# Cross-attention and FFN: order of the transposes behind the scores, first queries in quarters, centred rows into FFN

### What does this kernel compute?

```python
def attend(text, features, Wq, bq, Wk, bk):
    Q = einsum('btx,dx->btd', text, Wq) + bq
    K = einsum('bpx,dx->bpd', features, Wk) + bk
    attn = softmax(einsum('btd,bpd->btp', Q, K) * D ** -0.5)
    return einsum('btp,bpd->btd', attn, features)

x = x + attend(layernorm(x), ctx, Wq, bq, Wk, bk)          # x [32, 56, 512], ctx [32, 1500, 512]
x = x + einsum('bsi,io->bso', layernorm(x), sign) * softplus(scale)
```

### What does the change do?

- The split of the scores is gone: all 16 blocks run, then the transposes of y, the queries, FFN, and behind FFN the transposes of x of the next but one step into `bank_c` (steps 0 and 1 still transpose the next step's x behind the scores). Its statistics and normalisation on VectorE, its load and ScalarE's copy move accordingly; 11 instead of 10 blocks are turned ahead.
- The first queries come in four quarters, each with its own bank, bias addition and spread; scores of step 0 wait for a quarter at a time. The first keys are turned in fewer, larger pieces from block 6 on.
- Biases and scale are loaded straight into columns by DMA; the matmuls that brought them there are gone, and 14 warming matmuls stand in one piece before the weights.
- The signs go to `x1`, `x1n` and `probsT`, and no longer to `keys1`, and are split in quarters; all of the keys of step 1 are loaded without waiting for them. In step 0 the spread of the next queries comes behind the copies of the probabilities.
- `x1n` holds centred rows (`x1` minus its mean). GpSimd multiplies the inverse deviation by the softplus, and `finish` applies the product.
- The last FFN is done in quarters (transposes, high and low parts) and in two halves of columns, each added and stored on its own.

```diff
--- before.py
+++ after.py
+AHEAD = 11
+EARLY = 6
 LOW = -1e30
...
-        signs = keys[1][:, 1, KT_N - C:KT_N, :]
...
+        signs = [x1, x1n] + [probsT[:, 6 * i:6 * i + 6, :].rearrange("p k r -> p (k r)")[:, 0:D] for i in range(2)]
...
-                if not is_first(p):
+                if is_first(p):
+                    sp.wait_ge(xn_ready, 2)
+                    load_x(2, x_norm, x_norm_loaded)
+                else:
                     sp.wait_ge(result_ready, p)
                     store(p - 1)
+                if not (is_first(p) or is_last(p, 2)):
+                    sp.wait_ge(xn_ready, p + 3)
+                    load_x(p + 3, x_norm, x_norm_loaded)
...
-            def y_rstd(p):
...
+                if is_first(p):
+                    pool.wait_ge(softplus_ready, 1)
+                pool.wait_ge(yrstd_ready, p + 1)
+                nc.gpsimd.tensor_tensor(ygain[par][0:R, :], yrstd[0:R, :], softplus[0:R, :],
+                                        ALU.mult).then_inc(ygain_ready, 1)
...
+            def first_q_spread(yc):
+                act.wait_ge(first_q_copied, yc + 1)
...
             def probs_copy(p, g):
                 bank = (bank_b[:, :], scores[:, 0, :], scores[:, 1, :])[g]
                 act.wait_ge(probsT_full, p * GROUPS + g + 1)
+                if is_first(p):
+                    act.wait_ge(signs_split, C)
...
-            for n, b in ((0, bq), (1, bk)):
-                act.dma_start(b_rows[n], b.rearrange("(a x) -> a x", a=1)).then_inc(b_loaded, 16)
-            act.dma_start(gain_in[:], scale.rearrange("(a b) -> a b", a=1)).then_inc(b_loaded, 16)
+            act.dma_start(bqc, bq.rearrange("(p c) -> p c", c=C)).then_inc(b_loaded, 16)
+            act.dma_start(bkc, bk.rearrange("(p c) -> p c", c=C)).then_inc(b_loaded, 16)
+            act.dma_start(gain, scale.rearrange("(a b) -> a b", a=1).to_broadcast([128, 1])).then_inc(b_loaded, 16)
...
-            act.wait_ge(q_half_copied, 1)
-            q_spread_half(0, q_half_spread)
-            act.wait_ge(q_copied, 1)
-            q_spread_half(1, q_spread_act)
-            act.wait_ge(sign_loaded, 16)
-            copy(signs_high[:, :, :], signs).then_inc(signs_high_ready, 1)
+            for yc in range(C):
+                first_q_spread(yc)
+            act.wait_ge(crep_full, 1)
+            nc.scalar.activation(crep[:], attended[:, :], ACT.Copy, scale=SCALE).then_inc(crep_ready, 1)
+            act.wait_ge(sign_loaded, 64)
...
             def step(p, par, half):
-                if not is_last(p):
-                    x_copy(p + 1)
+                if is_first(p) or is_second(p):
+                    x_copy(p + 1, bank_a)
                 if not is_first(p):
                     y_high(p - 1)
                 exps(p)
-                if not is_last(p):
+                if not (is_first(p) or is_last(p)):
                     q_spread_two(p + 1)
                 for g in range(GROUPS):
                     probs_copy(p, g)
+                if is_first(p):
+                    q_spread_two(p + 1)
+                elif not is_last(p, 1):
+                    x_copy(p + 2, bank_c)
                 if not is_last(p):
                     q_spread_odd(p + 1)
...
+            FIRST_Q = (bank_c, attended, bank_a, bank_b)
+
+            def first_q_add(yc):
+                dve.wait_ge(first_q_full, yc + 1)
+                if yc == 0:
+                    dve.wait_ge(qbias_ready, 2)
+                nc.vector.tensor_scalar(qT[:, 0, yc, :, :].rearrange("p b t -> p (b t)"), FIRST_Q[yc][:, 0:2 * T],
+                                        qbias[:, yc:yc + 1], None, ALU.add).then_inc(first_q_copied, 1)
+                dve.wait_ge(first_q_copied, yc + 1)
+                for i in (0, 2):
+                    f = (i + 2) % QUADS
+                    nc.vector.tensor_copy(qT[QUAD * i:QUAD * (i + 2), 2, yc, :, :],
+                                          qT[QUAD * f:QUAD * (f + 2), 0, yc, :, :]).then_inc(first_q_spread_dve, 1)
...
-            def x1_normalise(p):
-                dve.wait_ge(yrstd_ready, p + 1)
+
+            def x1_centre(p):
+                dve.wait_ge(ymv_ready, p + 1)
                 if not is_first(p):
                     dve.wait_ge(yT_full, p)
                     dve.wait_ge(out_stored, p * 32)
-                nc.vector.tensor_scalar(x1n[0:R, :], x1[0:R, :], ymv[0:R, 0:1], yrstd[0:R, :],
-                                        ALU.subtract, ALU.mult).then_inc(x1n_ready, 1)
+                nc.vector.tensor_scalar(x1n[0:R, :], x1[0:R, :], ymv[0:R, 0:1], None,
+                                        ALU.subtract).then_inc(x1n_ready, 1)
...
-            dve.wait_ge(smalls_full, 1)
-            nc.vector.tensor_copy(smalls[:], bank_b[:, 0:2 * C + 1]).then_inc(smalls_copied, 1)
-            dve.wait_ge(smalls_copied, 1)
+            dve.wait_ge(b_loaded, 48)
...
-            for j in range(J):
-                if j in (6, 11):
-                    dve.wait_ge(qbias_ready, 2)
-                if j == 6:
-                    dve.wait_ge(q_half_full, 1)
...
-                turn_third(1, j, turned_parts)
+            for j in range(EARLY):
+                turn_thirds(1, 1, j, turned_parts)
+                if j % 2 == 1:
+                    first_q_add(j // 2)
             dve.wait_ge(first_loaded[2], 32)
-            for j in range(J):
-                turn_third(2, j, turned_ready)
-            dve.wait_ge(crep_full, 1)
-            nc.vector.tensor_scalar(crep[:], attended[:, :], SCALE, None, ALU.mult).then_inc(crep_ready, 1)
-            x_stats(1)
-            dve.wait_ge(xstat_ready, 2)
-            x_aggregate(1)
+            for j in range(EARLY):
+                turn_thirds(2, 1, j, turned_ready)
+                if j == 1:
+                    for yc in range(EARLY // 2, C):
+                        first_q_add(yc)
+            for j in range(EARLY, J):
+                turn_thirds(1, 2, j, turned_ready)
+                if j == J - 4:
+                    x_stats(1)
+                    dve.wait_ge(xstat_ready, 2)
...
@@ -605,32 +630,42 @@
                     turns(p, par, half, (AHEAD + 1,))
                     x1_aggregate(p - 1)
                     turns(p, par, half, (AHEAD + 2, AHEAD + 3))
-                    x1_normalise(p - 1)
+                    x1_centre(p - 1)
+                    if not is_last(p, 1):
+                        x_stats(p + 2)
+                        dve.wait_ge(xstat_ready, p + 3)
                     turns(p, par, half, range(AHEAD + 4, J))
+                    if not is_last(p, 1):
+                        x_aggregate(p + 2)
                 softmax_bias(p, par)
+                if not (first or is_last(p, 1)):
+                    x_normalise(p + 2)
                 if first:
-                    split_signs()
+                    dve.wait_ge(signs_high_ready, C)
+                    for c in range(C):
+                        nc.vector.tensor_tensor(signs_low[:, c, :], signs[c][:, :], signs_high[:, c, :].bitcast(F32),
+                                                ALU.subtract).then_inc(signs_split, 1)
                 else:
                     y_low(p - 1)
                 if not last:
                     q_add(p + 1)
                 if not first:
-                    finish(p - 1)
+                    finish(p - 1, 1 - par)
                 row_sums(p)
                 nxt = (p + 1, 1 - par, half + par)
...
-            x1_normalise(p)
-            y_low(p)
-            finish(p)
+            x1_centre(p)
+            for c in range(C):
+                dve.wait_ge(last_high_ready, c + 1)
+                nc.vector.tensor_tensor(x1nT_low[:, c, :], scores[:, c, 0:R], x1nT_high[:, c, :].bitcast(F32),
...
-            LATE = 2
-
-            def score(p, js):
-                if js[0] == 0:
-                    if is_first(p):
-                        pe.wait_ge(q_half_spread, 10)
-                        pe.wait_ge(turned_parts, 2 * J)
-                    else:
-                        pe.wait_ge(q_spread_act, p * 10 + 10)
-                    if not is_first(p):
-                        pe.wait_ge(exp_ready, p * GROUPS)
-                for j in js:
-                    if is_first(p) and j == J // 2:
-                        pe.wait_ge(q_spread_act, 10)
+            def score(p):
+                if is_first(p):
+                    pe.wait_ge(turned_parts, J + EARLY)
+                else:
+                    pe.wait_ge(q_spread_act, p * 10)
+                if not is_first(p):
+                    pe.wait_ge(exp_ready, p * GROUPS)
+                for j in range(J):
+                    if is_first(p) and j % QUADS == 0:
+                        pe.wait_ge(first_q_spread_act, 8 * (j // QUADS) + 8)
+                        pe.wait_ge(first_q_spread_dve, 2 * (j // QUADS) + 2)
                     pe.wait_ge(turned_ready, p * J + j + 1)
...
             pe.wait_ge(consts_ready, 1)
-            keep_warm(bank_a, 8)
-
-            pe.wait_ge(b_loaded, 48)
```

(172 more changed lines are left out.)

45 lines of the change are left out of this document (15 added, 30 removed).

### What does the profiler show before the change?

How to read it: one execution, slowest core, us unless ns; L and a number is a source line. 1 busy time by engine, 2 the same in 40 slices (tenths; PEclk the granted TensorE clock), 3 DMA queues, 4 the chain that set the end, 5 groups by cost and what they waited for, 6 DMA issues and landing times.

```text
span 523.3 us, 14506 instructions
## 1 busy us (share of the span) xinstructions
PE 512.4 (98%) x6010; PEld 295.7 (57%) x6010; DVE 367.6 (70%) x643; ACT 177.0 (34%) x357; POOL 26.8 (5%) x75
## 2 busy tenths in 40 slices
PE   8989899999999999999999999999999999999996
PEld 7467356474736556473645647473655647364544
DVE  2778687859496776949586785949677694957622
ACT  2163507052341606043250705234070604325020
POOL 1100000001000000100000000100000010000000
PEclk9999999999999999999999999999999999999999
DMA  8992691927457291937649192845729193770000
GB/s 305 400 372 102 240 375 48 423 88 326 190 225 308 102 413 36 390 130 280 252 162 371 39 428 84 324 192 222 312 100 416 35 390 130 283 234 18 20 19 18
DMA packets 21687, 115.15 MB, mean 220 GB/s; under 512 B 2977, under 2 KB 2977, under 8 KB 9379
## 3 DMA queue, kind: packets, MB, share of 16 engines
q1 hardware_dynamic: 21658, 114.81, 56.4%
q10 hardware_dynamic: 6, 0.00, 0.0%
HBM read 111.13 MB, written 3.67 MB: 219 GB/s over the span
## 4 chain that ended last, share of the span: by engine, by line
PE 95%; DVE 3%; DMA 1%; ACT 0%; issue 0%; ACTq 0%; POOLq 0%; POOL 0%
PE scores L723 33%; PE attended L698 32%; PE bank_c L671 10%; PE scores L763 3%; PE bank_a L737 3%; PE bank_a L733 3%; PE bank_a L734 3%; PE scores L683 3%; PE bank_a L656 2%; PE bank_b L662 1%; PE bank_b L683 1%; DMA gain_in<-in_L_ffn_scale 1%; DVE turned L435 1%; PE bank_b L751 1%; DVE gmax L477 1%; DVE signs_low L595 0%
## 5 line engine op out<-in xcount | busy, mean ns | idle before, releaser
L420 DVE STREAM_TRANSPOSE turned<-keys 128x768 f32<-128x768 f32 x240 | 219.8, 952 | 8.0 <-DMA keys<-in_ctx 4.4
L723 PE MATMUL scores<-turned,qT 32*56 32x384 f32 (+1 forms) x4096 | 172.7, 478 | 0.1
L698 PE MATMUL attended<-keys,probsT 125*56 125x512 f32 x768 | 168.2, 594 | 1.4 <-ACT probsT L326 1.4
L723 PEld LDWEIGHTS scores<-turned,qT 32*56 32x56 f32 x4096 | 94.5, 124 | 71.6 <-issue 28.8
L698 PEld LDWEIGHTS attended<-keys,probsT 125*56 125x56 f32 x768 | 51.9, 130 | 105.4 <-issue 103.7
L326 ACT ACTIVATE qT<-qT 32x448 f32<-32x448 f32 (+3 forms) x170 | 93.9, 552 | 8.1 <-DVE qT L454 3.3
L326 ACT ACTIVATE xnT<-bank_a 128x448 f32<-128x448 f32 x16 | 8.7, 545 | 222.6 <-PE bank_a L656 222.6
L477 DVE TENSOR_REDUCE gmax<-scores 120x4 f32<-120x1536 f32 x16 | 28.1, 1758 | 63.6 <-PE scores L723 63.6
L671 PEld LDWEIGHTS bank_c<-xnT,wqk 128*128 128x128 f32 x496 | 56.6, 192 | 9.1 <-issue 9.1
L671 PE MATMUL bank_c<-xnT,wqk 128*128 128x112 f32 x496 | 59.4, 278 | 0.0
L362 ACT ACTIVATE probs<-scores,ebias 120x512 f32<-120x512 f32 x48 | 32.5, 684 | 53.1 <-DVE ebias L484 53.1
(11 more groups left out here) (80 smaller groups left out, 299.7 us busy)
## 6 DMA issues: line engine op xcount, KB each, us to landing
keys<-in_ctx SPq DMA_DIRECT2D x95, 1024.0 KB, 8.0
x_norm<-in_x SPq DMA_DIRECT2D x32, 112.0 KB
x_res<-in_x SPq DMA_DIRECT2D x32, 112.0 KB
out<-x1n SPq DMA_DIRECT2D x32, 112.0 KB
keys<-in_L_xattn_Wk SPq DMA_DIRECT2D x2, 512.0 KB, 5.2
keys<-in_L_xattn_Wq SPq DMA_DIRECT2D x2, 512.0 KB, 6.2
keys<-in_L_ffn_sign SPq DMA_DIRECT2D x1, 1024.0 KB, 21.9
keys<-in_ctx SPq DMA_DIRECT2D x1, 896.0 KB
```

The lines of the kernel that those rows point to most:

```text
L420: nc.vector.transpose(turned[:, j, :, :, :].rearrange("p b k c -> p (b k) c"), keys[par][:, :, :, QUAD * j:QUAD * (j + 1)].rearrange("p b ...
L698: mm = pe.matmul(attended[b * HALF:b * HALF + T, :], probsT[0:Q, k, b * HALF:b * HALF + T], keys[par][0:Q, b, k, :], start=(k == 0), stop= ...
L723: mm = pe.matmul(columns[b * HALF:b * HALF + T, :, 0:n], qT[rows, (j - i) % QUADS, j // QUADS, b, :], turned[rows, j, b, :, 0:n], start=(j ...
```

### How long did it take before?

| what | value |
|---|---|
| time, median of 3 runs (lowest, highest) | 525.43 us (525.2, 525.96) |
| the profiled execution: its own time, its span | 525.1 us, 523.3 us |
| TensorE matmul busy (PE) | 512.4 us, 98% |
| VectorE busy (DVE) | 367.6 us, 70% |
| ScalarE busy (ACT) | 177.0 us, 34% |
| chain that ended last | PE 95%, DVE 3%, DMA 1% |
| of it: scores L723, attended L698, queries L671 | 33%, 32%, 10% |
| granted TensorE clock over the span | 1.0 |

### What did the forecast say?

TensorE was taken to bound every step, its instructions in a step unchanged. Gains of 2.4 + 0.5 (steps), 8.0 (start) and 1.7 (end) make 12.6 us off 525.4, hence 512.8 us, range 509.8 to 516.5.

### What happened to the run time?

The edit saved 2.9% of the run time.

The kernel after takes 510.15 us (509.81 to 510.56), the kernel before, timed beside it, 525.63 us: a ratio of 0.9706, 95% interval 0.9689 to 0.9723, or 15.5 us less. The profiled execution has a span of 508.0 us against 523.3, 15.3 us less, and these can be followed by two marks on TensorE's timeline, the first attention product of step 0 and that of the last step.

A forecast was written before the change was run, and what follows sets the result against it.

The forecast's parts named there:

- Start: Up to the first attention product: put near 47.4 us instead of 55.38, a gain of 8.0 us.
- The first scores: In step 0: the first quarter's spread lets scores begin near 29.5 us instead of 36.95.
- ScalarE's copy of x behind the scores: In the start: this copy is exposed, a loss of about 0.7 us against the gain.
- Steps: Score blocks of each step: the cut costs 0.15 us or a little more and goes, about 2.4 us over 16 steps.
- the last step: Transposes of y there move into the wait for the softmax, a gain of 0.5 us.
- The transposes of x behind FFN: In the steps: these transposes keep their length behind FFN.
- VectorE would not bind: Between attention and its last turned block VectorE has about 7.7 us of work; TensorE wants that block only at 9.7.
- The rival: Row statistics delay VectorE, TensorE waits about 1 us in 15 steps; start and end give 3 and 2: 535.4 us; slower 0.03.
- End: After the last attention product: centring and the overlap of quarters and halves give 1.7 us together.
- Centring: At the end: centring needs no wait for GpSimd, a gain of 0.93 us.
- quarters and halves: At the end: they overlap copies and the last addition, an estimated gain of 0.8 us.

### Why was the prediction right, and where its terms were off?

The prediction was 512.8 us (509.8 to 516.5); the kernel takes 510.15. The main cause of the 15.5 us is the start: the first attention product comes at 45.23 us instead of 55.38, 10.15 us sooner. 7.44 of these come from the product of the weights: 5.38 because it no longer stands behind the matmuls that turned the biases into columns, and 2.06 because it runs at full pace from its beginning. Put into the kernel before alone, direct loads of the biases and 14 warming matmuls gave 518.37 us against 524.88.

- **Start, forecast 8.0 us, measured 10.15.** The place of the gain was right: the weights' product began at 6.43 us (forecast near 7) instead of 11.81. The step that was mis-sized is the product's own length. It was taken as nearly fixed (queries 5 to 6 us sooner, where they came 7.44 sooner), but before the change its first instructions took 0.86 us each as far as 16.1 us, and after it all took 0.43: 10.40 us for 24 of them instead of 12.46, 2.06 us. With 1 warming matmul instead of 14 they took 12.36 us again and the kernel 512.2 us. The Trainium skill ("TensorE: Matmul & The Clock Gate", "What's actually happening") says that an array that has been idle runs at half of its 2.4 GHz; the factor of two in these durations agrees with it. Scores began at 27.65 us, forecast 29.5.
- **Quarters and order in step 0.** The first scores were to begin with the first quarter of the queries, and the stretch from queries to scores fell from 7.79 to 5.93 us; no run put the quarters back alone, so that these 1.86 us are theirs is read from the trace and not shown. Putting the copies of the probabilities ahead of the spread is worth 1.53 us by the trace (with the spread ahead again the first attention product came at 46.76). The forecast that ScalarE's copy of x behind the scores would be exposed (about 0.7 us) was right: TensorE waits 0.63 us for it in step 0, and the stretch from scores to attention gained only 0.85 us in all.
- **Steps, forecast 2.4 + 0.5 us, measured 3.06: nearly the right sum of terms that were each off.** The reason was right, that a cut in the scores costs switches of TensorE. Its size was not: 0.15 us was read from the second piece of the scores alone, and a cut also lengthens the transposes in it and the queries behind it. With the cut put back alone a step took 29.93 us instead of 29.59, 0.34 us, the same as before the change, and the kernel 514.49 us. Scores in row groups of 32 and the other matmuls use the array in different tilings; the Trainium skill ("TensorEngine Tiling (Array Packing)", "Key Properties") says that a change of tiling mode drains the engine, and the trace agrees with 0.10 to 0.16 us in each of three stretches of a step, the scores, the transposes and the queries; that a drain is what takes this time is not shown apart from it. Eleven steps gained 0.33 us each, 3.6 in all; step 14, which transposes no x, 0.5; the last step 0.72, where 0.5 was forecast. Against this stand two losses that the forecast left out: step 1 took 30.46 us, 0.55 more than before, as it transposes x twice (0.41 us) and waits for the copy, and step 3 of the profiled execution took 31.12 us, 1.2 more than before and 1.53 over its neighbours. That the sum came out near the forecast is luck.
- **The transposes of x behind FFN "keep their length".** Right, 0.41 us there, and the saving depends on that place: with scores whole and x right behind them a step took 30.04 us and the kernel 516.12, since the queries then wait for ScalarE's copy.
- **VectorE would not bind.** Right: from step 4 to step 13 every period is 29.59 to 29.60 us, and the waits of TensorE's matmuls show none for turned keys. The rival, in which row statistics between the turns hold TensorE up by 1 us a step, did not occur.
- **End, forecast 1.7 us, measured 2.09.** Centring took the wait for GpSimd out and gave 0.97 us (forecast 0.93); quarters and halves gave 1.12 (estimated 0.8), the term that was too small: with the last FFN whole again the end took 20.66 us instead of 19.54.

What stays open: which of the two made the product slow before the change, the 18 one-column matmul instructions ahead of it or the warming, of which 8 matmuls stood ahead of those and only 4 right ahead of the product, since both were changed together; what the quarters of the first queries, the larger turned pieces and the new place of the signs give, each by itself; and what stopped TensorE in step 3.

### What carries over to other kernels?

Where TensorE is the bound, look first at what it does before its first long product: short matmuls that only move small data hold the product up by their own time and may leave the array at its slower pace besides. Count the changes between row-group matmuls and whole-array ones in a loop, and read their price from all stretches around them, start to start, not from the one that was split. When work is moved out of such a cut, give its result a whole stage to be copied in before the next reader, or the wait eats the switch.

### What did the runs show of the hardware that was not expected?

- The page shows a granted clock of 1.00 for every stretch of the start before, also from 11.8 to 16.1 us where matmuls ran at half of their later pace (0.86 us instead of 0.43). That 1.00 is no reading: the trace's first record of the clock stands at 16.16 us, just where the pace doubles. In the kernel after it stands at 5.51 us, where the warming instructions go from 0.21 to 0.11 us each, and with 1 warming matmul the trace has none, though the pace doubles between 10.1 and 10.8 us. So at the start the pace of equal instructions tells the clock, and the mean of 1.0 over the span of the kernel before does not show its slow start.
- A granted clock of 0.50 did show in the run with the direct biases alone, from 27.8 to 31.2 us, after TensorE had been busy 1.30 of 3 us. From there to the first attention product that execution lost 1.4 us of the lead that its queries had.
- TensorE stopped without any wait that the profile shows: for 0.90 us in step 3 of the kernel after, likewise at 129 us in the runs with the scores cut again (0.65 us) and with the last FFN whole again (0.61), not at all there in the run with ScalarE's spread of the next queries back ahead of the copies of the probabilities, and in the chain of waits of the run with x right behind the scores:

```profile
92.57 0.96 issue
```

Such stops cost up to 1.5 us in a step, and are of the size of the smaller effects looked for here, so those are better read from the marks of a trace than from times. One thing the traces tell of them: each kernel moves its instructions by DMA in blocks of 16 KB, and in the kernel after three such blocks come between 115 and 132 us (queue q8 of the view of DMA for that stretch), around the long step 3:

```profile
q8 instruction: 3, 0.05, 1.2%
```

The same view from 140 to 384 us has no such line, and there every step took 29.59 us. In both kernels and all six variants of them steps 5 to 11 of a trace agree to 0.02 us, with at most one such block in them, and all longer steps among the second to the fourteenth lie where blocks were being moved. But most steps with blocks in them were not longer, the kernel before had no such stop at all, and no run changed the blocks alone: that instructions came late is a guess that fits, and is not shown.
